# Moving the batch statistics to the head of their step in a pipelined attention stage

### What does this kernel compute?

```python
x = x + 0.5 * ffn(layernorm(x))        # mixture of 8 experts, top 2
x = x + attention(layernorm(x))        # 4 batches of 512 tokens, width 256, 16 heads of 16, causal
x = x + 0.5 * ffn(layernorm(x))

def layernorm(x, eps=1e-5):
    m = mean(x, -1); v = var(x, -1)
    return (x - m) / sqrt(v + eps)

def attention(h):
    q, k, v = heads(h @ w_qkv.T)
    probs = softmax(causal(q @ k.T / sqrt(16)))
    return (probs @ v) @ w_o.T
```

### What does the change do?

The item `normalize` stands at the head of its step. In the first steps (v < -1) that is ahead of the batch work and the scores, in the others ahead of the first scores and keys. Nothing else changes: the instructions of every engine are the same, and the item's place in the list is another for VectorE and GpSimd (the two engines that take part in it).

```diff
         b = (v - FIRST + 1) // PER_BATCH
         normal = [("normalize", b)] if (v - FIRST + 1) % PER_BATCH == 0 and 0 < b < BATCH else []
         if v < -1:
-            return work + sum(S, []) + normal
-        return (S[0] + N[0] + S[1] + N[1] + turns + N[2] + S[2] + N[3] + S[3] + normal + work + outputs + S[4] + N[4] + S[5] +
+            return normal + work + sum(S, [])
+        return (normal + S[0] + N[0] + S[1] + N[1] + turns + N[2] + S[2] + N[3] + S[3] + work + outputs + S[4] + N[4] + S[5] +
                 N[5] + project)
```

### What did one profiled run look like?

How to read it: one execution, slowest core, us unless ns; L and a number is a source line. 1 busy time by engine, 2 the same in 40 slices (tenths; PEclk the granted TensorE clock), 3 DMA queues, 4 the chain that set the end, 5 groups by cost and what they waited for, 6 DMA issues and landing times. The chain is left out here.

```text
span 869.4 us, 15775 instructions
## 1 busy us (share of the span) xinstructions
PE 762.8 (88%) x6076; PEld 666.5 (77%) x6076; DVE 451.9 (52%) x848; ACT 370.2 (43%) x611; POOL 310.9 (36%) x363
## 2 busy tenths in 40 slices
PE   5789999999999567888887877876899999999995
PEld 3479999999999545555555554454699999999995
DVE  7755444544463055767576575257454445444630
ACT  4215534554453101556555455423155445444531
POOL 3164364446322361232141122101634644463223
PEclk9899999999999877799999999887999999999998
DMA  9334454245401233220122100051434542454112
GB/s 331 108 120 113 114 148 125 59 124 145 126 7 19 25 97 146 75 75 15 65 78 100 63 25 19 25 185 37 131 90 123 146 127 49 136 138 126 17 18 24
DMA packets 60070, 80.27 MB, mean 92 GB/s; under 512 B 11140, under 2 KB 46980, under 8 KB 59988
## 3 DMA queue, kind: packets, MB, share of 16 engines
q1 hardware_dynamic: 44660, 60.35, 20.7%
q0 software_dynamic: 15360, 19.23, 12.1%
HBM read 51.72 MB, written 19.01 MB: 81 GB/s over the span
## 5 line engine op out<-in xcount | busy, mean ns | idle before, releaser
L610 DVE SCALAR_TENSOR_TENSOR second_h_lo<-second_ps_h,second_h_hi 128x320 fp32r<-128x320 f32 x128 | 62.9, 492 | 106.0 <-ACT second_h_hi L469 106.0
L610 DVE SCALAR_TENSOR_TENSOR first_h_lo<-first_ps_h,first_h_hi 128x320 fp32r<-128x320 f32 x128 | 62.9, 492 | 104.5 <-ACT first_h_hi L469 104.5
L386 POOL DMA_INDIRECT out_dram<-second_scaled,second_add_now x40 | 69.4, 1734 | 117.2 <-ACT second_scaled L462 113.8
L386 POOL DMA_INDIRECT after_first<-first_scaled,first_add_now x40 | 69.4, 1735 | 115.4 <-ACT first_scaled L462 112.8
L1100 DVE TENSOR_REDUCE at_maxima<-at_ps_front 128x4 f32<-128x512 f32 (+2 forms) x96 | 95.9, 1038 | 14.8 <-PE at_ps_front L1228 14.7
L984 POOL TENSOR_SCALAR_AFFINE_SELECT at_probs<-at_probs 128x512 f32<-128x512 f32 x64 | 39.8, 635 | 154.9 <-ACT at_probs L1040 154.0
L1040 ACT ACTIVATE at_probs<-at_ps_keys 128x768 f32<-128x768 f32 (+1 forms) x96 | 81.6, 876 | 24.8 <-PE at_ps_keys L1259 23.4
L721 PE MATMUL first_ps_o<-first_w_hi,first_h_hi 128*128 128x256 f32 x320 | 91.2, 285 | 0.0
L721 PE MATMUL second_ps_o<-second_w_hi,second_h_hi 128*128 128x256 f32 x320 | 91.1, 285 | 0.0
L721 PE MATMUL first_ps_o<-first_w_lo,first_h_hi 128*128 128x256 f32 x320 | 90.0, 281 | 0.0
L721 PE MATMUL first_ps_o<-first_w_hi,first_h_lo 128*128 128x256 f32 x320 | 90.0, 281 | 0.0
(11 more groups left out here) (271 smaller groups left out, 1758.8 us busy)
## 6 DMA issues: line engine op xcount, KB each, us to landing
first_w_raw<-in_L_ffn_w_dram SPq DMA_DIRECT2D x16, 1024.0 KB, 8.5
second_w_raw<-in_L_ffn_w_dram SPq DMA_DIRECT2D x16, 1024.0 KB, 7.3
at_q_stack<-at_pre_hi SPq DMA_DIRECT2D x16, 256.0 KB, 2.4
at_k_stack<-at_pre_hi SPq DMA_DIRECT2D x16, 256.0 KB, 2.5
x<-_attn_hidden_states_dram SPq DMA_DIRECT2D x4, 512.0 KB, 5.6
normed_rows<-first_xn SPq DMA_DIRECT2D x4, 512.0 KB, 6.9
x<-after_first SPq DMA_DIRECT2D x4, 512.0 KB, 5.4
at_q_stack<-at_pre_lo SPq DMA_DIRECT2D x8, 256.0 KB, 2.6
```

Of the source, the lines that this page charges most:

```text
L386: pool.indirect_dma_start(sum_rows, bass.IndirectOffsetOnAxis(ap=add_now[par][:, s:s + 1], axis=0), scaled[par][:, s, :], None, bounds_che ...
L610: v.scalar_tensor_tensor(h_lo[:, f, a * HALF:(a + 1) * HALF], ps_h[:, f % 2, a, 0:HALF], 0.0, h_hi[:, f, a * HALF:(a + 1) * HALF].bitcast( ...
```

### What were the times without the change?

| what | value |
|---|---|
| time, median of 3 runs | 869.98 us (868.45 to 871.14) |
| profiled execution | 871.14 us, span 869.4 us |
| mean granted TensorE clock | 0.952 of full speed |
| TensorE matmul busy | 762.8 us, 88% |
| VectorE busy | 451.9 us, 52% |
| ScalarE busy | 370.2 us, 43% |
| GpSimd busy | 310.9 us, 36% |
| granted clock from 319 to 354 us, 354 to 376, 376 to 405 | 0.65, 0.89, 1.00 |
| VectorE busy from 319 to 354 us, 376 to 405 | 20.26 us of 35, 22.56 us of 29 |
| row maxima on VectorE (line 1100) | 96 instructions, 95.9 us busy |
| bn_stats ahead of the attention (line 1070) | 16 instructions of 409 ns; the only wait for a load of rows was before the first |

### What happened to the run time?

The edit cost 0.66% of the run time.

The changed kernel takes 874.98 us (median of 4 runs) where the kernel before takes 869.22 us in the same call; the ratio is 1.0066, with a 95% interval of 1.0040 to 1.0094. In a later call it took 874.68 us against 869.50 us (ratio 1.0052, 1.0031 to 1.0073). One of the ten runs of that later call took 1105.85 us at a mean granted clock of 0.645 and is left out of its ratio. The change is slower by 5 to 6 us, and the measured time lies above the predicted range.

A forecast was written before the change was run, and what follows sets the result against it. The prediction took VectorE, which TensorE waits for around a unit's border, as the bound in the attention stage. It summed 870.0 - 2.5 (batch 1) + 3.6 (batches 2 and 3) = 871.1 us, range 868.6 to 873.4.

The forecast's parts named there:

- the wait: Batches 2 and 3: the block lands right ahead of the first scores' reduction, for which TensorE's transposes already wait 0.37 us.
- the step that failed: Batches 2 and 3: everything behind in TensorE's order moves by nearly the block's length, 1.95 us, twice, 3.9 us.
- slack: Batches 2 and 3: perhaps 0.3 us taken off the 3.9 us by which TensorE's later work moves.
- The sum: Whole kernel: 870.0 - 2.5 for batch 1 + 3.6 for batches 2 and 3 = 871.1 us.
- the mechanism: Batch 1: its block moves into VectorE's idle 4.45 us gap ahead of the stacks and is free, gaining 1.4 to 1.9 us.
- the turning of the rows: Batch 1's eight transposes, 2.56 us with short waits on GpSimd, no longer wait for its normalized rows; about 1 us gained.
- the other side: Batches 2 and 3: TensorE's or ScalarE's slack swallows the shift, only batch 1's gain stays, 867.3 us; faster by over 0.3%: 0.09.
- its part of the normalization: Batches 2 and 3: GpSimd starts earlier, but its rows are wanted a whole unit later, so nothing is won.

The follow-up runs named there:

- half blocks: The changed kernel, but for batches 2 and 3 only two of the four bn_stats stand at the head of the step; 868.64 us, ratio 1.0006 to before.

### Why was the prediction wrong?

**The cause.** The attention goes through 16 units of four heads, and TensorE cannot transpose a unit's negated maxima before VectorE has reduced the next unit's first scores. Moving the statistics of batches 2 and 3 ahead of that reduction made TensorE stand still for 2.29 and 2.39 us, where it had stood 0.37 and 0.46, and in each pause its granted clock fell from 1.00 to 0.50, for about 7 and 10 us. The two steps cost 3.63 and 4.58 us; of that the delay itself is 1.93 and 1.95, and the rest is work at half clock. The number that shows it: with the blocks of batches 2 and 3 alone moved the kernel took 878.28 us, 8.8 over before, and with 18 unread matmuls in the very same pause 872.82, 3.3 over, though VectorE kept TensorE's transposes waiting just as long. Of the 5.5 us between these two the traces show 1.38 and 1.98 in the two steps, where the clock now held, and 1.88 between units 9 and 10, where a third drop was gone; that this third drop follows from the two blocks is not shown. With the full change and the same matmuls in the pauses the kernel took 871.49 us and not 874.98; there the clock held in the first of the two steps, and in the second it held over the pause but fell 4.4 us behind the matmuls, and that step still cost 3.5 us.

**Batches 2 and 3: the wait was right, and the step that failed is its price.** The prediction said that everything behind the block moves by its length, 1.95 us, twice, less 0.3 of slack. With the clock held up the delay came out at about that length (1.93 and 1.95 us, and no slack). The sum took TensorE's speed behind the wait as given. It should have had a third term, for the clock: (3.63 - 1.93) + (4.58 - 1.95) = 4.3 us, and 1.9 more for the drop between units 9 and 10. The trace before held a hint of that, three stretches of 1 us in the first scores of the same stage, where TensorE did almost nothing for 1 us and the clock fell right behind it:

```profile
337.00:338.00 1.00, 0.06 (x2) 1.00 1.01 373
338.00:339.00 1.00, 0.83 (x8) 0.62 1.00 383
339.00:340.00 1.00, 1.00 (x8) 0.50 0.64 252
```

(Columns: stretch, its length, TensorE busy and instructions, granted clock, DMA share, GB/s.) It was no more than a hint: with two of each block's four bn_stats moved, pauses of 1.02 and 1.12 us in the two steps left the clock at 1.00.

**Batch 1: the mechanism held, its size in part by luck.** The forecast was that its block would vanish in a 4.45 us gap of VectorE's, worth 1.4 to 1.9 us, and that the turning of the rows would lose its waits for GpSimd, worth 1 us more: 2.5 together. The block did vanish in the gap, and the turning starts 1.44 us sooner and is 0.62 us shorter. By unit 1 that is 2.03 us, the same within 0.01 in all five traces with this move. The trace's 2.65 us has 0.6 more, and they are the clock's, which was back at 355 us and not at 359: the kernel with only batches 2 and 3 moved gained 0.63 us there as well. With batch 1's move alone the kernel took 867.31 us, 2.2 under the 869.51 of before, with a ratio of 0.9986 and an interval (0.9970 to 1.0003) that includes 1.

**The sum.** From each unit's first instruction of the negation on VectorE, a mark that both traces have, unit 15 starts 7.47 us later than before: -2.65 + 3.63 + 4.58 + 1.89 = 7.45. In the traced pair 3.9 of it comes back at the attention's end, where only the execution of before ran at half clock from 540 us on; over the medians 5.2 to 5.8 us remain. Without what the clock gave and took, an estimate from the traces' terms is 870.0 - 2.0 + 3.9 = 871.9 us, inside the predicted range of 868.6 to 873.4. Two small slips changed nothing: the block's length read from its rows (342.56 to 344.49) is 1.93 us and not 1.95, and the other side's 867.3 us should have been 870.0 - 2.5 = 867.5.

**GpSimd: right.** The forecast was that its part of the normalization would start earlier and win nothing for batches 2 and 3. TensorE's weight loads waited for normalized rows three times before and once after, for batch 0's, and the steps of batches 2 and 3 show no gain.

**The clock's two levels.** Whole stretches show a granted clock of 0.50 or 1.00. The Trainium skill, in "TensorE: Matmul & The Clock Gate", Part 1, has the array run at 1.2 GHz when idle and at 2.4 when busy, by an activity monitor. The traces agree: 0.50 and 1.00 are the two levels that whole stretches show. The same part says that the moment of the change depends on a phase that is the chip's own, so that it varies between runs. That the same pause of 1.2 us ahead of unit 10's transposes kept the clock in the trace before and lost it in the one after fits this; the phase itself is seen in no trace here.

### What carries over to other kernels?

A delay in front of a matrix engine that runs at full clock can have two prices: its length, and, if it makes the engine stand still long enough, the work after it at half speed; here 1.93 to 1.95 us of late VectorE work cost 3.3 to 4.6. So before moving work ahead of a reduction that TensorE waits for, find the gap where the consumer waits for something else (batch 1's place ahead of the stacks, the old place of batches 2 and 3 behind the fourth scores). To tell the two prices apart, fill the pause with matmuls nobody reads and time it again. And before a gain is put down to a move, see whether the granted clock is the same in both traces over the stretch where it shows.

### What did the runs show of the hardware that was not expected?

- Single pauses of 2.29 us and 2.39 us, between work that keeps TensorE mostly busy, took the clock down for about 7 and 10 us, in both traces of the change. Pauses of 1.02 and 1.12 us at the same places took nothing. The fall can also come after the pause: with batches 2 and 3 alone moved, the transposes behind the 2.39 us still took 0.60 us each group, and the clock fell some 1.3 us after the pause, for about 7 us.
- The same instructions behind the same pause of 1.2 us (the transposes ahead of unit 10) kept the clock in three traces (before, batch 1 alone, batches 2 and 3 with the pause filled) and lost it in five (the change twice, batches 2 and 3 alone, the full change with the pause filled, half blocks). Which of the two an execution gets isn't settled here, and no instruction near it differs.
- The clock can fall with no long pause ahead of it: with batch 1 alone moved it went to 0.50 at 364 us and stayed there for about 7 us, at a cost of 1.6 us, and from 355 us to there TensorE's longest wait was 0.72 us.
- The spread of the times goes with such drops: over 23 runs of the kernel before the mean granted clock lies between 0.950 and 0.962, and the time between 867.23 and 873.59 us, the slower runs mostly at the lower clocks.
